# Moving the small operations of a weight turn from VectorE to ScalarE in a 12-layer bidirectional state-space kernel

## The edit

The five kinds of small operation go from DVE's list to ACT's. On ACT, `vec` is copied in part 0, behind the exponential and ahead of the first copy out of PSUM. The sign of A is no longer an instruction of the turn: the copy `a_step` of every iteration becomes an activation with scale -1. In part 5 ACT waits for PE's bias sum and for `vec`, makes `pbias` in two one-column activations, and scales the two halves of `wt[0]` in place. DVE's list has no weight turn any more. ACT's waits on `bias_ready` and `a_neg` go; PE's wait for `bias_ready` counts two per layer.

```diff
@@ ACT, weights(part, layer, n) @@
                     nc.scalar.activation(a_cur[:], raw_a[:], ACT.Exp).then_inc(a_exp, 1)
+                    act.wait_ge(dtp_out, n * (2 * FILLS))
+                    act.wait_ge(diag_ready, n * DT)
+                    nc.scalar.copy(vec[:], raw_vec[:]).then_inc(vec_copied, 1)
                 for j in range(4):
                     if part == ACT_TURNED[j]:
                         copy_turned(j)
                 if part == PARTS - 1:
+                    act.wait_ge(bias_sum, layer + 1)
                     act.wait_ge(vec_copied, layer + 1)
-                    act.wait_ge(bias_ready, layer + 1)
-                    act.wait_ge(a_neg, layer + 1)
+                    for e in range(DT):
+                        nc.scalar.activation(pbias[:, e:e + 1], bank[0][:, e:e + 1], ACT.Identity,
+                                             bias=vec[:, PB_, e:e + 1]).then_inc(bias_ready, 1)
+                    act.wait_ge(turned_out, layer * 4 + 4)
+                    for c in range(DT):
+                        nc.scalar.activation(wt[0][:, c, :], wt[0][:, c, :], ACT.Copy,
+                                             scale=vec[:, G_, c:c + 1]).then_inc(scaled, 1)
@@ ACT, prepare @@
                 if k == A_STEP_AT:
-                    nc.scalar.copy(a_step[s][:], a_cur[:]).then_inc(a_ready, 1)
+                    nc.scalar.activation(a_step[s][:], a_cur[:], ACT.Copy, scale=-1.0).then_inc(a_ready, 1)
@@ PE, weights, part 5 @@
                     pe.wait_ge(scaled, (layer + 1) * DT)
-                    pe.wait_ge(bias_ready, layer + 1)
+                    pe.wait_ge(bias_ready, (layer + 1) * DT)
@@ DVE @@
-            def weights(part, layer, n):
-                if part == 0:
-                    dve.wait_ge(raw_loaded, (layer + 1) * (16 * RAW_DMAS))
-                    dve.wait_ge(dtp_out, n * (2 * FILLS))
-                    dve.wait_ge(diag_ready, n * DT)
-                    nc.vector.tensor_copy(vec[:], raw_vec[:]).then_inc(vec_copied, 1)
-                    dve.wait_ge(a_exp, layer + 1)
-                    nc.vector.tensor_scalar(a_cur[:], a_cur[:], -1.0, None, ALU.mult).then_inc(a_neg, 1)
-                if part == PARTS - 1:
-                    dve.wait_ge(bias_sum, layer + 1)
-                    dve.wait_ge(vec_copied, layer + 1)
-                    nc.vector.tensor_tensor(pbias[:], bank[0][:, 0:DT], vec[:, PB_, :], ALU.add).then_inc(bias_ready, 1)
-                    for c in range(DT):
-                        nc.vector.tensor_scalar(wt[0][:, c, :], wt[0][:, c, :], vec[:, G_, c:c + 1], None,
-                                                ALU.mult).then_inc(scaled, 1)
...
-                    for i in range(2):
-                        weights(k + i - W_AT)
...
-            run_layers(weights, slots, prepare, nothing, tail, nothing, dve)
+            run_layers(nothing, slots, prepare, nothing, tail, nothing, dve)
```

More of the change, by code:

```diff
@@ L156, in conv_seq_kernel @@
         a_exp = sem("a_exp")
-        a_neg = sem("a_neg")
         scaled = sem("scaled")
```

## The computation

```python
def _block(x, p):                       # x: (batch, 1024, 256), weights of one layer
    ln_g, ln_b, pw, pb, cfw, cfb, cbw, cbb, dbcw, dtpw, dtpb, alog, dp = p
    xn = (x - mu) / jnp.sqrt(var + LN_EPS) * ln_g + ln_b
    xp = jnp.einsum('bld,ed->ble', xn, pw) + pb
    z  = jax.nn.silu(xp)
    xf = softplus(einsum(xp, cfw) + cfb);  x1 = _ssm(xf, dbcw, dtpw, dtpb, alog, dp)
    xb = softplus(einsum(xp reversed, cbw) + cbb);  x2 = _ssm(xb, ...) reversed
    return x1 * z + x2 * z + x

def _ssm(x, dbc_w, dtp_w, dtp_b, A_log, Dp):
    A = -jnp.exp(A_log)                                  # (256, 16)
    delta, Bm, Cm = split(einsum(x, dbc_w)); delta = softplus(einsum(delta, dtp_w) + dtp_b)
    h_t = exp(delta_t * A) * h_(t-1) + delta_t * B_t * x_t
    y_t = sum over the 16 states of h_t * C_t;  return y + x * Dp
```

## Baseline

| | |
|---|---|
| time, median of 3 runs | 21357.69 us (21353.32 to 21362.39) |
| the profiled execution's own time | 21369.71 us |
| its span, from first to last instruction | 21368.0 us |
| mean granted clock of TensorE | 0.972 |
| busy: DVE, POOL, PE, ACT | 95%, 93%, 87%, 54% of the span |

### One profiled run, no edit

How to read it: one execution, slowest core, us unless ns; L and a number is a source line. 1 busy time by engine, 2 the same in 40 slices (tenths; PEclk the granted TensorE clock), 3 DMA queues, 4 the chain that set the end, 5 groups by cost and what they waited for, 6 DMA issues and landing times.

```text
span 21368.0 us, 192558 instructions
## 1 busy us (share of the span) xinstructions
PE 18544.1 (87%) x46368; PEld 7562.4 (35%) x46368; DVE 20295.4 (95%) x11964; ACT 11614.4 (54%) x12349; POOL 19973.1 (93%) x8174
## 2 busy tenths in 40 slices
PE   7888888888888888888888888888888888888888
PEld 3333333333333333333333333333333333333333
DVE  7999999999999999999999999999999999999999
ACT  5555555555555555555555555555555555555554
POOL 7999999999999999999999999999999999999998
PEclk9999999999999999999999999999999999999999
DMA  4555555555555555555555555555555555555555
GB/s 161 183 185 176 188 180 178 186 183 181 181 186 183 181 184 181 180 182 183 181 184 186 180 179 186 185 180 179 188 179 183 185 181 183 184 184 179 183 186 175
DMA packets 1101818, 3886.20 MB, mean 182 GB/s; under 512 B 147584, under 2 KB 158336, under 8 KB 1100416
## 3 DMA queue, kind: packets, MB, share of 16 engines
q1 hardware_dynamic: 1023616, 3733.38, 50.1%
q0 software_dynamic: 26112, 100.67, 2.6%
q10 hardware_dynamic: 50688, 36.88, 0.7%
HBM read 3744.62 MB, written 134.22 MB: 182 GB/s over the span
## 4 chain that ended last, share of the span: by engine, by line
issue 34%; DVE 21%; PE 19%; POOL 16%; ACT 4%; DMA 3%; DVEq 1%; ACTq 0%; POOLq 0%; SPq 0%
DVE ring L815 13%; PE y L658 11%; POOL ring L353 9%; DVE bv L799 6%; PE bv L648 3%; DMA c<-c_rows 3%; PE bank L676 3%; POOL delta L393 2%; ACT dA L492 2%; POOL parts L383 1%; DVE w L829 1%; PE bank L723 1%; DVE wt L791 1%; POOL v L361 1%; POOL u L401 1%
## 5 line engine op out<-in xcount | busy, mean ns | idle before, releaser
L353 POOL TENSOR_TENSOR ring<-ring,c 128x1024 f32<-128x1024 f32 x6144 | 14334.4, 2371 | 364.4 <-DVE ring L815 346.2
L658 PE MATMUL y<-ring,ident 128*128 128x512 f32 x24576 | 11839.9, 610 | 564.2 <-POOL ring L353 470.2
L815 DVE TENSOR_TENSOR_SCAN ring<-dA,bv 128x1024 f32<-128x1024 f32 x5376 | 12024.4, 2272 | 100.3
L492 ACT ACTIVATE dA<-delta,a_step 128x1024 f32<-128x1024 f32 x5376 | 6021.2, 1146 | 3033.6 <-DVE ring L815 2412.7
L799 DVE TENSOR_TENSOR bv<-u,bv 128x1024 f32<-128x1024 f32 x5376 | 6337.2, 1214 | 829.6 <-PE bv L648 369.3
L658 PEld LDWEIGHTS y<-ring,ident 128*128 128x128 f32 x24576 | 4775.1, 195 | 4922.0 <-issue 3549.8
L648 PE MATMUL bv<-parts,select 128*128 128x512 bf16 x10752 | 3312.8, 390 | 2069.8 <-DVE ring L815 1851.0
L648 PEld LDWEIGHTS bv<-parts,select 128*128 128x128 bf16 x10752 | 733.8, 99 | 5981.8 <-DVE ring L815 5148.2
L492 ACT ACTIVATE bv<-delta,a_step 128x1024 f32<-128x1024 f32 x768 | 859.6, 1119 | 2421.0 <-DVE ring L815 2383.4
L361 POOL TENSOR_TENSOR v<-u,v 128x1024 f32<-128x1024 f32 x768 | 1813.6, 2361 | 122.2 <-DMA v<-c_rows 120.9
L815 DVE TENSOR_TENSOR_SCAN ring<-bv,v 128x1024 f32<-128x1024 f32 x768 | 1739.3, 2265 | 11.0 <-PE y L658 6.8
(11 more groups left out here) (66 smaller groups left out, 10937.1 us busy)
## 6 DMA issues: line engine op xcount, KB each, us to landing
c<-c_rows SPq DMA_DIRECT2D x6144, 512.0 KB, 4.5
v<-c_rows SPq DMA_DIRECT2D x768, 512.0 KB, 5.0
out_dram<-z POOLq DMA_DIRECT2D x96, 1024.0 KB, 11.9
pre<-out_dram SPq DMA_DIRECT2D x88, 1024.0 KB, 5.3
c_rows<-dbc ACTq DMA_DIRECT2D x192, 128.0 KB, 1.9
pre<-in_x_dram SPq DMA_DIRECT2D x8, 1024.0 KB, 5.1
out_dram<-in_x_dram SPq DMA_DIRECT2D x8, 1024.0 KB, 19.1
raw_w<-in_L_conv_proj_w_dram ACTq DMA_DIRECT2D x12, 256.0 KB, 5.7
```

The source lines that it names most:

```text
L353: nc.gpsimd.tensor_tensor(ring[k % NR][:], ring[k % NR][:], c_sb[k % NC][:], ALU.mult).then_inc(p_ready, 1)
L492: nc.scalar.activation(to[:], delta_of(d, s)[:, c, :], ACT.Exp, scale=a_step[s][:, c, n:n + 1]).then_inc(da_ready, 1)
L658: mm = pe.matmul(y[:, half(h)], ident[:], ring[k % NR][:, half(h)], start=(k % HALF_TILES == 0), stop=(k % HALF_TILES == HALF_TILES - 1), ...
L815: nc.vector.tensor_tensor_scan(h, a, b, 0.0, ALU.mult, ALU.add).then_inc(h_ready, 1)
```

## Measured

The edit saved 1.0% of the run time.

The changed kernel takes 21129.85 us (median of 4 runs, 21127.69 to 21148.16) against 21359.07 us for the kernel before (4 runs). The ratio is 0.9895, 95% interval 0.9878 to 0.9912: faster by 1.05%, 229 us between the medians. I had said 21140 us, in a range of 21110 to 21200. Its profiled execution took 21148.16 us, with a span of 21146.5 us, 221.5 us shorter than the span before.

The account below looks back on a forecast made before the run. DVE (95% busy) and POOL (93%) bound the kernel, feeding each other. Removing DVE's stalls gains 222 us, less 4 us given back, 218 us: from the median 21357.7 to 21140 us, range 21110 to 21200.

Parts of the forecast that it names:

- What the long rows are: DVE's vec copy, sign of A and scaling stand still beside busy POOL; the scaling takes 18.0 us in place of 0.34.
- three coincidences of DVE's and POOL's ends: In the last turn, DVE's vec copy, sign of A and first scaling each finish about when POOL work ends.
- Net cost of a turn: Excess of a turn iteration from tile 48's scan to the next first scan: 20.2 us, times 11 is 222 us.
- Second route: Turn's gross DVE busy time, 254.5 us, less 4.3 us of wait for u in each of 11 turns: 207 us.
- the stretch: Time from the scan of tile 48 to the next iteration's first scan: 56.84 us without a turn, 76.65 with the last.
- ACT late for tile 59: ACT's exponential of tile 59 delays DVE about 2.0 us, hidden inside the 3.87 us DVE then waits for u.
- Give-back: POOL's u comes 0.4 us late after ACT's cast for L383, costing 4 us over 11 turns; bounds zero and 41 us.
- ACT's prices: Work added on ACT: vec copy 0.24 us, two pbias columns about 0.24 each, two scalings 0.46 each; expected to cost nothing.
- DVE near 20040 us, POOL near 19973: Busy times expected after the change, POOL's as before, with a span near 21150 us.
- POOL's cast was not late: Rival: ACT and POOL's cast become the bound at the turn, 63 us given back, 21199 us; chance 0.12.
- nothing on DVE stood in for the removed instructions: Rival: POOL's long run blocks whatever DVE does next, only 12 us gained, 21346 us; chance 0.05.
- no table load was added: Rival: ACT's scaled copy or identity brings table loads of 1.283 us each, slower at 21414 us; chance 0.02.

Follow-up runs that it names:

- p1: Changed kernel plus one useless DVE tensor_scalar of 128x128 per iteration behind the scan of tile 59, factor constant or in SBUF: 22921.96 us.
- p2: Changed kernel plus one useless DVE instruction per iteration behind the scan of tile 59, a 128x14 copy or a 128x32 tensor_scalar: 22896.88 us.
- e3: Changed kernel with the two scalings back on DVE at their old place, as tensor_tensor with the factor in PSUM columns written by ACT: 21130.79 us.
- p5: Changed kernel plus one useless 128x128 SBUF-to-SBUF copy on ACT per iteration, behind the exponential of tile 61: 21142.76 us.
- p4: Changed kernel plus two useless one-column DVE sums behind the scan of tile 55 per iteration, in even batch elements followed by a 128x14 copy: 21203.27 us.
- e1: Kernel before with only the two scalings of wt moved to ACT; vec copy, sign of A and pbias stay on DVE: 21180.75 us, ratio 0.9917.
- e2: Changed kernel with pbias and the two scalings back on DVE; only the vec copy and sign of A leave it: 21308.02 us, ratio 0.9978.
- p3: Changed kernel plus one useless DVE instruction per iteration behind the scan of tile 55, a 128x14 copy or a 128x128 tensor_scalar: 21190.92 us.
- e4: Changed kernel with U_AT = (47, 55) in place of (47, 57), so POOL computes the second direction's u earlier: 21504.55 us, ratio 1.0071.

## Afterwards

### Why the prediction was right

- *What the long rows are.* Right in the main. The standstill was read from three coincidences of DVE's and POOL's ends; the runs show it: the same kind of instruction stands still elsewhere and on another tile (p1, p2), another kind at the same place and on the same tile does not (e3), and ACT does not (p5). The kind was drawn too wide, as "one input in SBUF, output in SBUF": p4's sums are of that form and take 0.28 us at most. The prediction names the shared port pair and says that the trace agrees. For the pair as the hardware behind it, the runs show only that it takes the two engines and this kind of instruction; e3's PSUM operand, the short sums of p4 and the undisturbed ACT copy agree with the Trainium skill (SBUF — State Buffer, "Who interferes with whom"). But by that section the later instruction stands until the earlier one is done, which would have been 2.0 us for the scaling; it stood 18.1 us, through seven instructions of POOL. Here the measurement decides.
- *Net cost of a turn, 20.2 us x 11 = 222 us.* Right: the mean of the 11 turns was 77.11 - 56.84 = 20.3 us, or 223 us in all.
- *Second route, 254.5 - 11 x 4.3 = 207 us.* Mis-sized. The 364.2 us of waits for `u` hold one of 77.0 us, which stands in the same row as the longest and belongs to the first iteration. The usual wait is (364.2 - 77.0) / 84 = 3.4 us, so the route gives 254.5 - 37.6 = 217 us and agrees with the stretch. A mean over a row with one large outlier was the mistake.
- *ACT late for tile 59, 2.0 us, hidden.* Measured 1.90 us, and behind it DVE still waits 2.30 us for `u`. Hidden as said.
- *Give-back 0.4 us x 11 for POOL's cast.* Measured 0.42 us in the last turn, and 57.26 - 56.80 = 0.46 us over the stretches.
- *ACT's prices.* 0.504 us for a scaling against the 0.46 I took, 0.258 against 0.24 for a `pbias` column, 0.218 against 0.24 for `vec`. All covered. (1.4 x 11 is 15.4 and not 16; nothing hangs on it.)
- *DVE near 20040 us, POOL near 19973.* 20040.8 and 19961.2.
- *The rivals.* None came. POOL's cast was not late, nothing on DVE stood in for the removed instructions, and no table load was added. The rule that speaks for VectorE (the Trainium skill, ScalarE: Activation LUTs, "Rules for kernel authors") holds for the bare durations, 0.34 against 0.504 us, and does not decide here.
- *What is left over.* Medians 229 us apart against the 218 forecast. The profiled executions differ by 221.5 us; the rest is how far each lay above its median, 10.6 and 18.3 us, which a sum over a trace can't foresee. Of the 18.3 us about 10 can be seen in the trace: in one iteration two of ACT's small DMA issues for the next weights took 4.0 and 4.4 us, and DVE waited 8.6 us for the exponential behind them, the longest such wait of the run. That the other executions lack it is not shown.

What stays open: why DVE gets in at nearly every seam behind tile 55 and at none behind tiles 59 and 61 until POOL pauses. It is not the size, not the factor, and not how far DVE's start is from the seam: the scaling started 0.32 to 0.35 us into a product and stood for 18 us, p4's copies started 0.34 to 0.43 us into one and mostly got in at its end. What the runs do show is when the long ones end. In all 221 standstills of over 10 us in the seven traces that have such (before, e1, e2, p1 to p4), DVE's instruction ends 0.03 to 0.16 us behind the end of a POOL instruction after which POOL pauses for 4.5 us or more. Taking POOL's reads of SBUF away to see whether its writes alone hold DVE was not tried.

### What to carry to other kernels

When one group's mean is far above its median, look at its longest instruction before its count, and lay its start and end beside the other engines' instructions; a busy engine may be standing still. Where POOL works without pause, keep DVE's copies and `tensor_scalar` from SBUF to SBUF out of the path, however few columns they have: give them to ACT, or write them as a `tensor_tensor` with one operand in PSUM, as e3 did. And price the removal by the stretch between two fixed points with and without the event, since waits that were hidden beneath it come back; and where a few of many are far longer than the others, don't spread their cost over all (p3).

### What the runs showed of the hardware beyond that

The length of the standstill is not tied to the instruction: 14 columns waited 2.4 us at one place and 21.6 us at another, through eight POOL instructions one after the other. The long ones ended where POOL had to pause, for DVE's next scan (the scaling, p1, p2) or for ACT's cast (the ones of 13.3 to 13.8 us), so it was what POOL still had to do that set their length. A short one can jump from 2.4 to 13.7 us in a few executions of the same place.

The standstill also cost TensorE its clock. The stretches of the last turn before (the 19 us of the scaling, the 22 us behind it) and the whole turn after; the third number from the end is the granted share:

```profile
19359.00:19378.00 19.00, 0.73 (x3) 0.13 (x2) 19.00 (x5) 3.23 (x3) 18.29 (x8) 0.58 0.38 137
19378.00:19400.00 22.00, 17.99 (x39) 6.91 (x38) 20.69 (x13) 6.63 (x6) 12.36 (x6) 0.82 0.40 144
```

```profile
19112.40:19169.70 57.30, 46.71 (x138) 20.32 (x136) 51.22 (x32) 34.05 (x45) 56.80 (x22) 0.99 0.45 160
```

With PE nearly idle for 19 us (0.73 us busy) the mean grant fell to 0.58 of full speed, and it was 0.82 in the next 22 us; after the change the turn runs at 0.99. In e4 the same shows in a row above: four matmuls behind a wait of 6.11 us took 3.78 us, and the next four 1.88 us; from 19485 to 19489 us the granted share was 0.50, the lower of the clock's two levels. Over the span the granted share rose from 0.972 to 0.979.
